# Two softmax sums of a head pair behind the second value product, their logarithm and inverse behind the next exponential

### What does this kernel compute?

```python
qkv = x @ w_qkv
q, k, v = jnp.split(qkv, 3, axis=-1)
q, k, v = (to_heads(q), to_heads(k), to_heads(v))
q1, q2 = jnp.split(q, 2, axis=-1)
k1, k2 = jnp.split(k, 2, axis=-1)
a1 = jax.nn.softmax(jnp.einsum('bhsd,bhtd->bhst', q1, k1) * scale, axis=-1)
a2 = jax.nn.softmax(jnp.einsum('bhsd,bhtd->bhst', q2, k2) * scale, axis=-1)
a = a1 - lam * a2
out = jnp.einsum('bhst,bhtd->bhsd', a, v)
rms = jnp.sqrt(jnp.mean(out * out, axis=-1, keepdims=True) + EPS)
out_n = out / rms * norm_w[None, :, None, :] * (1.0 - LAMBDA_INIT)
```

### What does the change do?

In a round TensorE's order was value product, sum, value product, scores; it becomes value product, value product, sum, scores. On ScalarE the logarithm and inverse of a sum stood behind the first exponential of their round; they now stand behind the third, ahead of the fourth. VectorE's uses of the inverse (`dve_sum` in round 5, the first `dve_post` in round 1) move from the round's first half to its second. In the last pair's post, in the feed-forward part, only the argument changes.

```diff
                     if gg >= 4:
                         pe_pv(e, gg - 3)
+                    late = P == LOWP and d < 6
+                    if gg >= 2 and not late:
+                        pe_pv(e, gg - 2)
                     if d == 1 and P:
                         pe_sum(e, P - 1, 1)
                     if d == 5:
                         pe_sum(e, P, 0)
-
-                    late = P == LOWP and d < 6
-                    if gg >= 2 and not late:
-                        pe_pv(e, gg - 2)
                     pe_score(e, P, k, 1)
                     pe_score(e, P, k + 1, 0)
...
-            if d == 1 and half == 0:
+            if d == 1 and half == 1:
                 act_sum_ln(e, X, 1)
                 act_sum_exp(e, X, 1)
...
                     act_exp(e, P, k, 0)
-                    if d == 5:
-                        act_sum_ln(e, P, 0)
-                        act_sum_exp(e, P, 0)
...
                     act_exp(e, P, k, 1)
                     act_exp(e, P, k + 1, 0)
+                    if d == 5:
+                        act_sum_ln(e, P, 0)
+                        act_sum_exp(e, P, 0)
                     if d in (1, 3, 5) and more:
                         act_tile(e, 24 + 3 * P + d // 2, TILE_BANK[d // 2])
...
-            if d == 1 and half == 0:
+            if d == 1 and half == 1:
                 e.wait_ge(s_rex, 2 * X + 2)
                 e.wait_ge(s_pv, 16 * X + 16)
...
-                        if d == 5 and half == 0:
+                        if d == 5 and half == 1:
                             dve_sum(e, P)
```

More of the change, by code:

```diff
@@ L1463, in scalar_program @@
                     if uu == 1:
-                        act_post(e, NPAIR - 1, 1, 0)
+                        act_post(e, NPAIR - 1, 1, 1)
                     if uu == 6:
@@ L1877, in vector_program @@
                         dve_post(e, NPAIR - 3, 15, 2)
-                        dve_post(e, NPAIR - 1, 1, 0)
+                        dve_post(e, NPAIR - 1, 1, 1)
                     if uu == 2:
```

### What does the profiler show before the change?

One profiled execution on the slowest core, in us unless ns is written; L12 is line 12 of the kernel. 1 busy time (PEld: TensorE's weight loads), 2 busy tenths in 40 slices (PEclk: granted clock), 3 DMA queues, 4 the chain that ended last, 5 costly groups with the idle time before them and its releaser, 6 DMA issues.

```text
span 3749.6 us, 57714 instructions
## 1 busy us (share of the span) xinstructions
PE 3705.7 (99%) x21736; PEld 2054.5 (55%) x21736; DVE 3151.7 (84%) x2918; ACT 2793.5 (75%) x3626; POOL 616.0 (16%) x281
## 2 busy tenths in 40 slices
PE   7999999999999999999999999999999999999999
PEld 6444444444444444444444444444468888888887
DVE  6899999999999999999999999988875555555554
ACT  4788888898888888888888888889863333333333
POOL 0101001023434344223222301320010000000000
PEclk9999999999999999999999999999999999999999
DMA  7544444444444544454555444544340101010010
GB/s 246 124 104 105 98 106 104 109 99 106 108 95 103 111 103 98 111 118 101 111 110 121 95 100 105 124 95 114 78 152 23 45 23 45 23 45 23 29 40 23
DMA packets 255351, 344.58 MB, mean 92 GB/s; under 512 B 118000, under 2 KB 142576, under 8 KB 254000
## 3 DMA queue, kind: packets, MB, share of 16 engines
q1 hardware_dynamic: 251504, 324.43, 36.4%
q0 software_dynamic: 3392, 15.73, 1.3%
q10 hardware_dynamic: 128, 0.03, 0.0%
HBM read 198.55 MB, written 131.07 MB: 88 GB/s over the span
## 4 chain that ended last, share of the span: by engine, by line
PE 88%; DVE 7%; issue 3%; ACT 1%; DMA 1%; ACTq 0%; DVEq 0%; SPq 0%
PE ps L886 22%; PE ps L861 16%; PE ps L955 13%; PE ps L1013 12%; PE ps L799 9%; DVE acc L1651 5%; PE ps L941 5%; PE ps L802 4%; PE ps L909 3%; PE ps L960 2%; PE ps L771 1%; PE ps L1049 1%; PE ps L1034 1%; PE ps L922 1%; ACT pr L1281 1%
## 5 line engine op out<-in xcount | busy, mean ns | idle before, releaser
L1281 ACT ACTIVATE pr<-ps 128x1024 f32<-128x1024 f32 x2048 | 1990.1, 1029 | 258.5 <-PE ps L861 252.5
L1651 DVE TENSOR_TENSOR acc<-acc,pr 128x2048 f32<-128x2048 f32 x768 | 1782.0, 2320 | 40.7 <-ACT pr L1281 10.8
L886 PE MATMUL ps<-pr,vst 128*32 128x512 f32 x8192 | 1011.1, 600 | 0.0
L861 PE MATMUL ps<-qst,kst 50*128 50x512 f32 x4096 | 782.2, 457 | 10.4 <-ACT pr L1281 7.5
L861 PEld LDWEIGHTS ps<-qst,kst 50*128 50x128 f32 x4096 | 337.7, 184 | 657.5 <-ACT pr L1281 457.3
L886 PEld LDWEIGHTS ps<-pr,vst 128*32 128x32 f32 x8192 | 213.5, 109 | 445.6 <-issue 436.4
L1450 ACT ACTIVATE rb<-ps,scf 128x512 f32<-128x512 f32 x228 | 157.1, 689 | 349.9 <-PE ps L960 349.9
L1013 PE MATMUL ps<-tP,hh_ 128*128 128x512 f32 x1024 | 399.7, 390 | 2.8 <-DVE hl_ L1872 2.8
L1013 PE MATMUL ps<-tP,hl_ 128*128 128x512 f32 x1024 | 398.9, 390 | 0.0
L799 PE MATMUL ps<-xt,wqh 128*128 128x512 f32 x1024 | 379.4, 422 | 2.2 <-DVE xt L1541 2.1
L477 POOL TENSOR_SCALAR xin<-xin,mv,rs 128x512 f32<-128x512 f32 x60 | 208.0, 3470 | 877.0 <-DVE rs L1570 877.0
(11 more groups left out here) (179 smaller groups left out, 3814.2 us busy)
## 6 DMA issues: line engine op xcount, KB each, us to landing
qst<-q_scratch SPq DMA_DIRECT2D x128, 256.0 KB, 4.7
kst<-k_scratch SPq DMA_DIRECT2D x128, 256.0 KB, 7.0
q_scratch<-stg SPq DMA_DIRECT2D x112, 256.0 KB
k_scratch<-stg SPq DMA_DIRECT2D x112, 256.0 KB
qst<-q_scratch SPq DMA_DIRECT2D x128, 128.0 KB, 4.9
kst<-k_scratch SPq DMA_DIRECT2D x128, 128.0 KB, 7.7
vst<-v_scratch SPq DMA_DIRECT2D x128, 128.0 KB, 4.7
xr<-in_L_attn_x_dram SPq DMA_DIRECT2D x64, 256.0 KB
```

Source lines behind the costliest of these rows:

```text
L861: ins = e.matmul(ps[:, 2 * c + hh, :], kst[rows, r, j, t * 128:(t + 1) * 128], qst[rows, r, j, c * 512:(c + 1) * 512], start=True, stop=True)
L886: ins = e.matmul(ps[32 * c4:32 * c4 + 32, 4 + j, :], vst[:, r, t, 32 * hh:32 * hh + 32], pr[:, sl, c, hh, :], start=(t == 0), stop=(t == 7 ...
L1281: e.activation(pr[:, sl, c, :, :], ps[:, 2 * c:2 * c + 2, :], ACT.Exp, scale=SCALE).then_inc(s_exp, 1)
L1651: e.tensor_tensor(acc[:, j, :], old, new, ALU.add).then_inc(s_add, 1)
```

### How fast was the old version?

| what | us |
|---|---|
| time, median of 3 runs (range) | 3753.06 (3751.36 to 3754.15) |
| time of the profiled execution | 3751.29 |
| span of the profiled execution | 3749.6 |
| TensorE products busy | 3705.7 (99%) |
| VectorE busy | 3151.7 (84%) |
| ScalarE busy | 2793.5 (75%) |
| exponentials of scores, ScalarE, 2048 of 1029 ns | 1990.1 |
| adds into `acc` from `acc`, VectorE, 768 of 2320 ns | 1782.0 |

### Faster or slower?

The kernel now needs 3.4% more time.

The changed kernel takes 3880.76 us (median; 3875.19 to 3886.2) against 3753.32 us: a ratio of 1.0345, with a 95% interval of 1.0333 to 1.0358, or 127 us more. The profiled execution's span grew by 134.9 us, from 3749.6 to 3884.5 us.

What follows compares the result with a forecast made beforehand. The prediction took TensorE to set the attention's pace, VectorE right behind (298.87 and 292.97 of 300 us busy). A loss of 96 us over 60 pairs less 45 us gained made about 50 us more: 3800 us, range 3735 to 3845 us.

Steps and rivals of the forecast that it cites:

- TensorE's gain from the sums' waits for VectorE: TensorE's waits for VectorE's last add ahead of a sum, 49.7 us in 88 waits, go almost wholly: 45 us gained.
- The cost on ScalarE: Logarithm and inverse move from ScalarE's gap to where it has no idle time; next scores held up 0.8 us, 96 us over 60 pairs.
- VectorE loses about as much as TensorE: In the attention, VectorE loses about as much as the held-up scores (some 0.8 us), waiting for exponentials and inverses.
- The way to the other side: Later rounds make good the held-up scores, VectorE's lateness being the true limit: 3712 us; faster by over 0.2% had chance 0.22.

### Why was the prediction wrong?

The prediction was 3800 us with a range of 3735 to 3845 us; the kernel took 3880.76 us. The direction was right, the loss 127 us instead of 47 us.

**The main cause of the measured outcome** is the place of logarithm and inverse on ScalarE. Before the change they filled a stretch in which ScalarE waits for scores anyway; behind the third exponential of the round they delay exponentials whose scores are ready, and TensorE's next scores wait for these. With ScalarE's and VectorE's part of the change alone the kernel took 3881.98 us, all of the loss. Leaving out the inverse, 0.63 us a sum, gave 76 us in the changed kernel (3804.78 us), with VectorE's uses as late as the change puts them, and 3 us in the kernel before (3746.98 us).

**TensorE's gain from the sums' waits for VectorE, put at 45 us,** is the step that failed most. The waits that the profile lists went (2.8 us left of 49.7 us), but they had cost TensorE little. With the changed kernel's places on ScalarE and VectorE and TensorE's old order, the time differs by 1 to 4 us. The 49.7 us were idle time of weight loads in the main. In the kernel before these show idle time where no engine is waited for as well, 0.29 us each (first line, from the source line of the sums), and TensorE's products for the sums themselves waited only 2.7 us (second line, from the list of waits; both 400 to 2700 us):

```profile
  issue: 28.9, 100
```

```profile
PE ps L909 <- DVE acc L1651: 2.7, 9, 0.4
```

In the timeline of the kernel before, a sum that nothing holds up starts 0.88 us behind its value product (1514.04 to 1514.92). Of the 99 sums between 405 and 2462 us, 80 start within 0.05 us of that, and the lateness of all 99 adds up to 6.5 us. That is what there was to gain, not 45 us. Idle time of weight loads shows where to look for short waits; it is not the time that they cost.

**The cost on ScalarE, put at 0.8 us a place and 1.6 us a pair** (a place is one sum with the round behind it, and a pair of heads has two), had the right mechanism and was somewhat short. ScalarE's stretch stands empty (1.42 us, 1.4 us expected), and the second half of the next scores waits for the later exponential. But the first half waits too (0.20 us), the scores come in two pieces, and the round behind a sum takes 6.10 us instead of 5.16 us: 0.94 us a place. The prediction also counted 60 pairs, without a reason, where there are 64. In the first 57 pairs two places of 0.94 us make 107 us; less the 6.5 us gained at the sums that is some 101 us by estimate, and 101.4 us were measured.

**The attention's end** is the term that the prediction did not have. In the last seven pairs a group of feed-forward products writes the bank that holds the sum and waits for the logarithm. Moved back, the logarithm made it wait 1.96 to 1.98 us in each of the seven, 13.8 us, and behind six of these waits TensorE ran on at a lower granted clock. These pairs lost 32.9 us, where 1.6 us a pair had made 11 us; with the old order for them alone the kernel took 3848.95 us, 31.8 us less.

**That VectorE loses about as much as TensorE** fits the whole change: the idle time before its adds rose from 95.8 to 217.5 us (the two groups of adds on the page). But its part alone is not free, though it got no term of its own: with VectorE's uses half a round later and nothing else, the kernel took 3800.86 us, 50 us more. The parts don't add up: 83 us for TensorE's order alone, 50 us for VectorE's part alone, 132 us for ScalarE's and VectorE's together, and 127 us for all three, each against the kernel before beside it. Where the scores wait for exponentials, VectorE seems to catch up: its lateness at the sums is 52 us in its part alone and 3.7 us with ScalarE's part beside it.

**The way to the other side**, that later rounds make the delay good, did not come: the second round behind a sum takes 4.91 us in the kernel before (1504.31 to 1509.22) and after (1521.73 to 1526.64).

Left open: ScalarE's part without VectorE's wasn't tried, as VectorE would have to wait for the later inverse in its old place. So how the 24.3 us that stay in the first 57 pairs without the inverse divide between the logarithm and VectorE is not shown.

In numbers: 101.4 us in the first 57 pairs, 32.9 us in the last seven and 0.6 us elsewhere are the 134.9 us between the profiled spans.

### What carries over to other kernels?

On an engine that works off its list in order, a piece of work is worth its place: put it where the engine waits anyway, and look for such gaps half a round before and after it, since a mean idle share (11% on ScalarE here) doesn't say that the idle time lies where the work goes. When a result comes later, list everything that waits for it, the freeing of its bank too, in every stage of the program. And before a wait that a profile shows is counted as a gain, look at how late the work behind it really starts: idle time before weight loads can be covered by products that are still running, as 49.7 us of it came to 6.5 us of late sums here.

### What did the runs show of the hardware?

TensorE's granted clock fell behind a single wait of some 2 us, in six of the seven pairs at the attention's end. The windows view of the kernel after around one of the seven (columns: stretch, us, busy us and count of PE, PEld, DVE, ACT and POOL, then granted clock, DMA share, GB/s):

```profile
2800.00:2802.00 2.00, 1.09 (x5) 0.49 (x3) 0.95 (x2) 1.99 (x3) 0.00 (x0) 1.00 0.99 160
2802.00:2804.00 2.00, 0.94 (x2) 0.83 (x3) 2.00 (x3) 1.65 (x3) 0.00 (x0) 0.70 0.75 220
2804.00:2806.00 2.00, 2.00 (x10) 0.70 (x12) 1.31 (x2) 0.52 (x1) 0.00 (x0) 0.50 0.22 83
2806.00:2808.00 2.00, 2.00 (x12) 0.39 (x8) 1.47 (x1) 1.42 (x2) 0.00 (x0) 0.50 0.00 0
```

TensorE had been busy, waited 1.98 us up to 2803.06, and then ran on at 0.50, the lower of its two levels (1.2 GHz); sixteen value products took 3.64 us there instead of 1.92 us, and 2.33 to 3.64 us in the six pairs. In one of the seven the same wait left them at 1.92 us, and the waits of 0.2 and 0.4 us in the first 57 pairs left the clock at 1.00. The Trainium skill's "TensorE: Matmul & The Clock Gate" (section "What's actually happening") says that the slow level is the default and that activity releases it, so that idle time brings it back; the rows agree in the direction. The price here was about as large as the wait itself. Of the 32.9 us of these pairs 13.8 us are the waits and 6.6 us the seven places in round 5 (0.94 us each), which leaves some 12 us by estimate. And in the timeline the products right behind the seven waits (three feed-forward products, four scores, sixteen value products) take 12 us more in all than if each had taken what they take in the pair whose clock stayed up (0.97, 0.73 and 1.92 us).
